# Row maxima of a fused attention kernel: in two halves of eight heads instead of one set of sixteen

### What does this kernel compute?

```python
x = L0_attn_X                                        # 16 x 256 x 128, float32
x = x + 0.5 * ffn(layernorm(x), w_gate, w_up, w_down)      # silu(gate) * up, fp4 grid
x = x + attn(layernorm(x), Wq, Wk, Wv, Wo, bo)             # A = softmax(mask(Q K^T / sqrt(8))); A V Wo + bo
x = x + 0.5 * ffn(layernorm(x), w_gate, w_up, w_down)
```

### What does the change do?

The row maxima are made, split, transposed and sent in two halves of eight heads. The S blocks go by groups of four heads, so that S0 to S5 cover heads 0 to 7. Each half is split into two bf16 parts instead of three: the upper half of the float32 word is read in place, and one subtraction writes the rest. `ns0` and `nm0` (heads 0 to 7) stand in the iteration of the scores, after S5 and S9; `ns1` and `nm1` (heads 8 to 15) where `nmS` and `nm` stood. ST0 waits for the first transfer and ST6 for the second. Two buffers of `nm` replace one. The diff, cut to its core:

```diff
+HALVES = 2
+HH = H // HALVES
+S_BLOCKS = [block for g in range(GROUPS) for block in ((0, HG * g, HG), (1, HG * g, 2), (1, HG * g + 2, 2))]
 PARTS = 3
 QROWS = PARTS * PARTS * D
-SROWS = QROWS + PARTS
+NM_PARTS = 2
+SROWS = QROWS + NM_PARTS
...
-    "S0 S1 S2 S3 S4 S5 S6 S7 S8 S9 S10 S11",
-    "nmS nm ST0 ST1 ST2 ST3 ST4",
+    "S0 S1 S2 S3 S4 S5 S6 S7 S8 S9 S10 S11 ns0 nm0",
+    "ns1 nm1 ST0 ST1 ST2 ST3 ST4",
...
 ATT_ORDER = """
-nmS ST5 S0 oT0 third  ST6 n0 S1  ST7 nm lnN S2 stack  ST8 S3 oT1 n1 AV0 AV1 bias
-ST9 oc0 xT S4  ST10 xTc lnS S5 yT  yTc ST11 lnA S6  ST0 lnE S7 wo qk c1
-ST1 wa S8  ST2 split S9 AV2 AV3  ST3 c2 oc1 sS S10 v  ST4 sA S11 sE
+ns1 ST5 S0 oT0 third  ST6 n0 S1  ST7 nm1 lnN S2 stack  ST8 S3 oT1 n1 AV0 AV1 bias
+ST9 oc0 xT S4  ST10 xTc lnS S5 yT  yTc ns0 ST11 lnA S6  ST0 lnE S7 wo qk c1
+ST1 wa S8  ST2 split S9 nm0 AV2 AV3  ST3 c2 oc1 sS S10 v  ST4 sA S11 sE
 """.split()
...
 NM_TURNS = ATT_UNROLL - 1
+NM_BUFFERS = 2
+FIRST_SCORES_AT = 4
...
-REST_SCORES = "S0 S1 S2 lnS S3 f.hT0 S4 lnA S5 f.hT1 S6 lnE S7 f.dn0 S8 f.dn1 S9 S10 S11"
+REST_SCORES = "S0 S1 S2 lnS S3 f.hT0 S4 lnA S5 f.hT1 S6 lnE S7 f.dn0 S8 ns0 f.dn1 S9 S10 nm0 S11"
...
-LAST_PROBS = "nmS ST5 oT0 n0  ST6 nm f.xq  ST7 oT1  ST8  ST9 n1  ST10  ST11 AV0 yT f.xr"
+LAST_PROBS = "ns1 ST5 oT0 n0  ST6 nm1 f.xq  ST7 oT1  ST8  ST9 n1  ST10  ST11 AV0 yT f.xr"
...
-        nm = sb("nm", [P, NT, H])
-        nm_rest = sb("nm_rest", [P, NT, H])
-        nm_parts = sb("nm_parts", [P, NT, PARTS, H], BF16)
-        nmT = sb("nmT", [PARTS * H, ATT_UNROLL, T], BF16)
+        nm = sb("nm", [P, NM_BUFFERS, HALVES, NT, NM_PARTS * HH])
+        nmT = sb("nmT", [NM_PARTS * HH, HALVES, ATT_UNROLL, T], BF16)
...
+        def nm_upper(s, half):
+            return nm[:, s % NM_BUFFERS, half].bitcast(BF16).rearrange("p j (w two) -> p j w two", two=2)[:, :, :, 1]
...
+            def load_nm(half):
+                heads = slice(HH * half, HH * half + HH)
+
+                def f(b, s, it):
+                    wait_apart(sp, taken["nm"], HALVES * b + half + 1, passed_sp)
+                    if not first(b, 1):
+                        wait_apart(sp, nm_loaded[half], 16 * b, passed_sp)
+                    sp.dma_start(q_stack[QROWS:SROWS, s, heads, :], nmT[:, half, s, :]).then_inc(nm_loaded[half], 16)
+                return f
...
+            def nm_copy(half):
+                def f(b, s, it):
+                    ps, done = wait_filled(f"nm{half}", b)
+                    if not first(b, NM_TURNS):
+                        act.wait_ge(nm_loaded[half], 16 * (b - NM_TURNS + 1))
+                    nc.scalar.copy(nmT[:, half, s, :], ps[0:NM_PARTS * HH, 0:P].bitcast(BF16)).then_inc(done, 1)
+                return f
...
             def row_max(c):
                 def f(b, s, it):
                     ps, done = wait_filled(f"S{c}", b)
-                    if c == 0 and not first(b, 1):
-                        dve.wait_ge(nm_step, 4 * (b - 1) + 2)
-                    j, h0, n = (0, 4 * c, 4) if c < 4 else (1, 2 * (c - 4), 2)
-                    nc.vector.tensor_reduce(nm[:, j, h0:h0 + n], ps[:, :].rearrange("p (h k) -> p h k", h=n), AX_X,
+                    if c == 0 and not first(b, NM_BUFFERS):
+                        dve.wait_ge(filled["nm"], HALVES * (b - NM_BUFFERS + 1))
+                    j, h0, n = S_BLOCKS[c]
+                    half, at = h0 // HH, h0 % HH
+                    nc.vector.tensor_reduce(nm[:, s % NM_BUFFERS, half, j, at:at + n], ps[:, :].rearrange("p (h k) -> p h k", h=n), AX_X,
                                             ALU.max, negate=True).then_inc(done, 1)
                 return f
...
+            def split_max(half):
+                def f(b, s, it):
+                    dve.wait_ge(taken["S"], CHUNKS * b + CHUNKS // HALVES * (half + 1))
+                    upper = nm_upper(s, half)
+                    nc.vector.tensor_tensor(upper[:, :, HH:], nm[:, s % NM_BUFFERS, half, :, 0:HH], upper[:, :, 0:HH], ALU.subtract).then_inc(nm_step, 1)
+                return f
...
             def scores(c):
 
-                j, h0, n = (0, 4 * c, 4) if c < 4 else (1, 2 * (c - 4), 2)
+                j, h0, n = S_BLOCKS[c]
...
+            def nm_transpose(half):
+                def f(b, s, it):
+                    ps, done = bank_for(f"nm{half}", b, it)
+                    if half and isinstance(b, int):
+                        keep_busy(ps, NM_BUSY.get(b, 0))
+                    wait_apart(pe, nm_step, HALVES * b + half + 1, passed_pe)
+                    o = ps[0:NM_PARTS * HH, 0:P].bitcast(BF16)
+                    for j in range(NT):
+                        last = nc.tensor.transpose(o[:, P * j:P * j + P], nm_upper(s, half)[:, j], ident_bf[:, :])
+                    last.then_inc(done, 1)
+                return f
...
             def scores_T(c):
...
-                    if c == 0:
-                        pe.wait_ge(nm_loaded, 16 * (b + 1))
+                    if c % (CHUNKS // HALVES) == 0:
+                        pe.wait_ge(nm_loaded[c // (CHUNKS // HALVES)], 16 * (b + 1))
```

More of the change, by code:

```diff
@@ L136 @@
 assert sorted(FFN_ORDER) == sorted(FFN_LAG) and sorted(FFN2_ORDER) == sorted(FFN2_LAG) and sorted(ATT_ORDER) == sorted(ATT_LAG)
-ATT_BANK = {"oT0": "at0", "oT1": "at0", "yT": "at0", "wo": "at0", "nm": "at1", "xT": "at1", "qk": "at1", "v": "at1"}
+ATT_BANK = {"oT0": "at0", "oT1": "at0", "yT": "at0", "wo": "at0", "nm0": "at1", "nm1": "at1", "xT": "at1", "qk": "at1", "v": "at1"}
 ATT_BANK.update({f"S{c}": f"s{c % 3}" for c in range(CHUNKS)})
@@ L142 @@
 AV_BANK = "ot0"
-SERIES = {k: (k, 0, 1) for k in ("xT", "qk", "v", "nm", "yT", "wo")}
+SERIES = {k: (k, 0, 1) for k in ("xT", "qk", "v", "yT", "wo")}
+SERIES.update({f"nm{n}": ("nm", n, HALVES) for n in range(HALVES)})
 SERIES.update({f"oT{j}": ("oT", j, NT) for j in range(NT)})
@@ L169, in bank_user_before, with place @@
     for back in range(it + 1):
-        for s in (earlier if back == 0 else users[::-1]):
-            if 0 <= it - back - ATT_LAG[s] < batches:
+        for s in sorted(users, key=lambda s: -place(s, it - back)):
+            if (back or place(s, it) < place(step, it)) and 0 <= it - back - ATT_LAG[s] < batches:
                 return s, it - back - ATT_LAG[s]
     return None
+def place(step, it):
+    return len(ATT_ORDER) if step == "nm0" and it == FIRST_SCORES_AT else ATT_ORDER.index(step)
 def first(b, n):
@@ L309, in macaron_kernel @@
         mask_q, mask_k = sb("mask_q", [MASK_ROWS, T], BF16), sb("mask_k", [MASK_ROWS, T], BF16)
-        ones = sb("ones", [PARTS, T], BF16)
+        ones = sb("ones", [NM_PARTS, T], BF16)
         half_power = sb("half_power", [P, NT])
@@ L435, in macaron_kernel @@
         parts_stored, stacks_loaded, bias_added = sem("parts_stored"), sem("stacks_loaded"), sem("bias_added")
-        nm_step, nm_loaded, masked, inv_ready = sem("nm_step"), sem("nm_loaded"), sem("masked"), sem("inv_ready")
+        nm_step, masked, inv_ready = sem("nm_step"), sem("masked"), sem("inv_ready")
+        nm_loaded = [sem(f"nm{n}_loaded") for n in range(HALVES)]
         stored = sem("stored")
@@ L481, in _ @@
             sp.dma_start(k_stack[QROWS:SROWS, :, :, :].rearrange("p s h t -> p (s h) t"),
-                         ones[:, :].unsqueeze(1).to_broadcast([PARTS, ATT_UNROLL * H, T])).then_inc(ones_stacked, 16)
+                         ones[:, :].unsqueeze(1).to_broadcast([NM_PARTS, ATT_UNROLL * H, T])).then_inc(ones_stacked, 16)
             for stack, rows, ready, steps in ((q_stack, mask_q, mask_q_ready, MASK_RUN + 1), (k_stack, mask_k, mask_k_ready, MASK_RUN + 2)):
@@ L505, in stack @@
                 sp.dma_start(q_stack[QROWS:SROWS, s].rearrange("p h t -> p (h t)").rearrange("p (n w) -> p n w", w=width),
[L506 to L515, removed]
+                             zeros_bf[0:NM_PARTS].rearrange("p h k -> p (h k)").unsqueeze(1)
+                             .to_broadcast([NM_PARTS, H * T // width, width])).then_inc(stacks_loaded, 16)
+            def load_nm(half):
[6 more added lines that the diff above has]
+                return f
+            sp_steps = {"stack": stack}
+            sp_steps.update({f"nm{n}": load_nm(n) for n in range(HALVES)})
+            att = Pipeline(ATT_ORDER, ATT_LAG, ATT_UNROLL, NB, sp_steps)
             att.peeled(range(att.start))
@@ L844, in _ @@
             nc.scalar.mul(wdT[0:KLAST, KT - 1, :], banks[7][0:KLAST, (KT - 1) * C:KT * C], 0.5).then_inc(wT_read, 1)
-            steps = {"lnN": a_norm, "xTc": a_x_copy, "c1": first_parts, "c2": second_parts, "v": v_copy, "nm": nm_copy, "yTc": y_copy}
+            steps = {"lnN": a_norm, "xTc": a_x_copy, "c1": first_parts, "c2": second_parts, "v": v_copy, "yTc": y_copy}
+            steps.update({f"nm{n}": nm_copy(n) for n in range(HALVES)})
             steps.update({f"ST{c}": exp(c) for c in range(CHUNKS)})
@@ L1141, in _ @@
                      "sE": lambda b, s, it: norm_variance(gln, b), "lnS": a_stats, "lnA": lambda b, s, it: norm_aggregate(aln, b),
```

(7 more changed lines are left out.)

### What does the profiler show before the change?

How to read it: one execution, slowest core, us unless ns; L and a number is a source line. 1 busy time by engine, 2 the same in 40 slices (tenths; PEclk the granted TensorE clock), 3 DMA queues, 4 the chain that set the end, 5 groups by cost and what they waited for, 6 DMA issues and landing times.

```text
span 474.9 us, 12583 instructions
## 1 busy us (share of the span) xinstructions
PE 398.1 (84%) x3510; PEld 287.8 (61%) x3518; DVE 417.4 (88%) x1132; ACT 318.4 (67%) x861; POOL 261.4 (55%) x494
## 2 busy tenths in 40 slices
PE   1769888988977999899889988889998768888886
PEld 0336566756764677676667666666554456656665
DVE  4999999999889989989888988888757999999994
ACT  4677888887634777777767777766762466666743
POOL 6565666564425767767667776655750443333331
PEclk9998999999999999999999999999799999999999
DMA  7887000002554554455444455540000000000001
GB/s 218 242 132 134 5 0 0 2 0 82 141 138 127 150 150 130 126 150 145 125 122 130 131 134 149 129 126 4 3 1 2 1 24 12 22 22 22 22 16 40
DMA packets 38441, 39.32 MB, mean 83 GB/s; under 512 B 1789, under 2 KB 35453, under 8 KB 36093
## 3 DMA queue, kind: packets, MB, share of 16 engines
q1 hardware_dynamic: 38397, 38.79, 31.3%
HBM read 21.91 MB, written 10.49 MB: 68 GB/s over the span
## 4 chain that ended last, share of the span: by engine, by line
PE 29%; issue 24%; DVE 19%; ACT 11%; DMA 10%; POOL 5%; ACTq 1%; POOLq 0%; DVEq 0%; SPq 0%
DMA q_stack<-nmT 10%; PE bank L1349 5%; PE bank L1376 5%; ACT probs L811 4%; PE bank L1316 3%; PE bank L1293 2%; PE bank L1380 2%; PE bank L1203 2%; DVE f_h L1042 2%; ACT hq_magic L688 2%; POOL hq_out L564 2%; DVE hq_normed L899 2%; PE bank L1154 2%; PE bank L1406 2%; PE bank L1204 2%
## 5 line engine op out<-in xcount | busy, mean ns | idle before, releaser
L1086 DVE TENSOR_REDUCE nm<-bank 128x2 f32<-128x512 f32 (+1 forms) x192 | 126.6, 682 | 21.2 <-PE bank L1316 18.7
L811 ACT ACTIVATE probs<-bank 128x512 f32<-128x512 f32 x192 | 109.4, 607 | 41.7 <-PE bank L1349 40.9
L640 POOL TENSOR_SCALAR_AFFINE_SELECT probs<-probs 128x256 f32<-128x256 f32 (+1 forms) x192 | 90.5, 485 | 62.3 <-ACT probs L811 59.9
L1349 PE MATMUL bank<-q_stack,k_stack 75*128 75x256 bf16 (+1 forms) x512 | 74.6, 250 | 16.3 <-DMA q_stack<-nmT 9.6
L1316 PE MATMUL bank<-k_stack,q_stack 127*128 127x256 bf16 (+1 forms) x512 | 73.2, 246 | 1.5 <-DVE nm L1086 1.5
L1349 PEld LDWEIGHTS bank<-q_stack,k_stack 75*128 75x128 bf16 x512 | 37.6, 98 | 35.8 <-ACT probs L811 14.7
L1203 PE MATMUL bank<-wguT,f_xT 128*128 128x352 f32 x128 | 52.4, 492 | 6.2 <-ACT f_xT L734 4.0
L1234 PE MATMUL bank<-wdT,f_hT 128*128 128x128 f32 (+1 forms) x384 | 53.4, 275 | 1.4 <-ACT f_hT L752 1.4
L1234 PEld LDWEIGHTS bank<-wdT,f_hT 128*128 128x128 f32 (+1 forms) x384 | 49.9, 192 | 6.5 <-issue 0.9
L741 ACT ACTIVATE f_silu<-bank 128x352 f32<-128x352 f32 x64 | 29.2, 456 | 30.6 <-PE bank L1204 30.4
L1204 PE MATMUL bank<-wguT,f_xT 128*128 128x352 f32 x128 | 48.7, 463 | 0.0
(11 more groups left out here) (152 smaller groups left out, 925.4 us busy)
## 6 DMA issues: line engine op xcount, KB each, us to landing
q_stack<-q_parts SPq DMA_DIRECT2D x16, 576.0 KB
k_stack<-k_parts SPq DMA_DIRECT2D x16, 576.0 KB
q_parts<-qk_parts SPq DMA_DIRECT2D x16, 192.0 KB, 2.1
k_parts<-qk_parts SPq DMA_DIRECT2D x16, 192.0 KB, 2.4
v_stack<-zeros_bf SPq DMA_DIRECT2D x1, 2048.0 KB, 10.5
k_parts<-qk_parts SPq DMA_DIRECT2D x16, 128.0 KB, 2.3
out_dram<-x_all SPq DMA_DIRECT2D x15, 128.0 KB, 1.8
q_stack<-mask_q SPq DMA_DIRECT2D x1, 1664.0 KB
```

The source lines that it names most:

```text
L640: nc.gpsimd.affine_select(out=v, in_=v, compare_op=ALU.is_ge, fill=0.0, base=0, pattern=[[0, heads], [1, P]], channel_multiplier=-1).then_ ...
L811: nc.scalar.activation(probs[:, c, :], ps[:, :], ACT.Exp, scale=SCALE).then_inc(done, 1)
L1086: nc.vector.tensor_reduce(nm[:, j, h0:h0 + n], ps[:, :].rearrange("p (h k) -> p h k", h=n), AX_X, ALU.max, negate=True).then_inc(done, 1)
L1349: last = nc.tensor.matmul(ps[:, w * n:w * n + w], k_stack[0:SROWS, s, HG * g + h, k0:k0 + P], q_stack[0:SROWS, s, HG * g + h, q0:T], start ...
```

### How long did it take before?

| what | before |
|---|---|
| time, median of 3 runs | 478.81 us (476.38 to 479.56) |
| span of the profiled execution | 474.9 us |
| TensorE matmul, busy | 398.1 us (84%) |
| VectorE, busy | 417.4 us (88%) |
| ScalarE, busy | 318.4 us (67%) |
| GpSimd, busy | 261.4 us (55%) |

### Did it help?

New time over old: 1.0108, so slower.

The changed kernel takes 482.33 us (median of 4 runs, 482.05 to 483.29), the kernel before in the same comparison 477.6 us (4 runs, 474.52 to 479.56). The ratio is 1.0108, 95% interval [1.0071, 1.0145]: about 1% slower, where 470 us and a gain were forecast. The profiled execution of the changed kernel took 482.31 us, with a span of 480.6 us (474.9 before).

What follows compares the result with a forecast made beforehand. No engine was taken as full in the attention stage: waits between engines and for the maxima's transfer hold a 13.57 us batch. A net 0.7 us over 13 batches gives 9 us, 478.8 to 470 us; 462 to 477 us, 8 times in 10.

Steps and rivals of the forecast that it cites:

- a wait on TensorE: At nm0, until VectorE finishes S8's maximum and the residual (0.68 us each) and frees qk's bank: some 0.4 us a batch lost.
- 0.93 us a batch won: TensorE's wait for the transfer of the row maxima, before the transposed scores, should go: 0.93 us a batch.
- 0.7 us net: Expected gain per batch in the attention stage, over 13 batches: 9 us, from 478.8 to 470 us.
- the prediction's strongest counter-case: TensorE stands the full 1.36 us at nm0, starving VectorE before S10: 484 us; slower by over 1% given 0.07.
- sending earlier: Halves sent over half of 13.57 us ahead of ST0 and ST6, longer than the transfer, so 0.93 us a batch goes.
- the split into two parts: VectorE's four splitting operations become two, some 0.45 us less; counted little because VectorE waits 1.3 us a batch.
- the transfer's own time: Transfer of the row maxima before ST0: 4.1 to 4.8 us in the chain, shorter than the new distances to ST0 and ST6.

### Why was the prediction wrong?

The change was forecast to win 9 us, to 470 us, and it lost about 5: 482.3 against 477.6 us, 1.1% slower.

**The main cause is a wait on TensorE, forecast at 0.4 us a batch and measured at 1.4 us.** The new step nm0 (the transposes of the first half's maxima) writes into the PSUM bank that held qk, the projection to queries and keys. That bank comes free only when VectorE has finished the row maximum of the score block S8 and, behind it, the residual of qk (qk less its first bf16 part). In the profile of the changed kernel TensorE stands 9.7 us in seven batches before those transposes. All that follows on TensorE stands with it: AV2 and AV3 (products of probabilities and values), ST3 (transposed scores) and S10 (the next scores for row maxima), so VectorE in turn waits 1.5 us for S10. With nm0 in another bank and nothing else changed the kernel took 468.2 us; with the bare wait put back into that kernel 483.9 us; with nm0 left in its bank but moved two places, behind AV2 and AV3, 470.2 us. So the wait in that place costs 12 to 16 us, about all of the loss and of the missing gain. By the Trainium skill (PSUM — Partial Sum Buffer, "Engine vs sequencer instructions") matmuls start and complete in program order; the trace agrees: AV2 starts at 237.62 us, right behind nm0 at 237.47.

**The step that failed is the size of that term.** The prediction set 0.93 us a batch won against 0.4 us lost to this wait, and counted 0.7 us net; the 0.2 us above the difference it did not itemise. It had both operations of the wait, 0.68 us each, and even named the outcome: the stand at its full 1.36 us and VectorE starved before S10, for 484 us. It took 0.4 us as likely without working it out. The trace of the kernel before has the place, and shows more: the maximum of S8, AV2 and the residual (start us, us, engine, line, operation):

```profile
...
217.28 0.69 DVE L1086 TENSOR_REDUCE nm<-bank 128x2 f32<-128x512 f32 x1 [0.45 <-PE bank L1316]
...
217.62 0.64 PE L1376 MATMUL bank<-probs,v_stack 128*32 128x256 f32 x8
...
217.89 0.68 DVE L1077 TENSOR_TENSOR qk_rest<-bank,qk_parts 128x512 f32<-128x512 f32 x1
...
```

TensorE comes to AV2, ahead of which nm0 was to stand, at 217.62 us; the residual ends at 218.57 us. So 0.95 us were open there, and 0.95 or 0.96 us in each of the eight batches between 190 and 290 us; with the 0.23 us that pass between residual and nm0 in the changed kernel, some 1.2 us. In the changed kernel it is a little more: when S8's scores are made (from 235.18 us), VectorE is still at the maximum of S7 (from 235.02 us) and has another sum of 0.41 us to do ahead of S8's. That the time came near the 484 us of the prediction's strongest counter-case is in part luck: that case had a batch 0.4 us longer, 0.8 us was measured (14.10 against 13.30 us), and 2.7 us came back behind the attention stage.

**The wait that the change removes was read rightly.** TensorE stood 0.93 us a batch for the transfer of the maxima; in the changed kernel that part is zero, and with the new stand out of the way 0.4 us of it (3.1 us in 100 us) are back. With the transfer sent to a spare tile in the kernel before, and no one waiting for it, the kernel took 470.8 us and a batch 12.48 instead of 13.30 us.

**Where the gain lies was read wrongly.** The prediction gave it to sending earlier and counted little of the split into two parts. Two parts alone, without halves, took the kernel before from 477.8 to 469.5 us, and TensorE's wait for the transfer from 6.9 to 2.2 us in 100 us. Two parts with halves, and nm0 out of qk's bank, took 468.2 us, so beside two parts the halves add nothing that can be told. Halves with three parts, and nm0 out of qk's bank, took 485.2 us, 7 us more than the kernel before, but with a new stand of 0.76 us a batch before nm0; what they would give without it is not known. With only the number of rows that are sent cut from three to two, and the four operations kept, the kernel took 472.3 us (ratio 0.9868 [0.9782, 0.9954]): the shorter transposes, copy and transfers give 2 to 10 us, and the share of the saved operations stays open.

**What lies under it is the traffic of the DMA queue.** In the kernel before the transfer of the maxima is issued 4.4 us behind the last of the transfers of the stacks (queries and keys, 1.1 MB), and lands within about 0.4 us of them. The queue also holds the next batch's store until the stacks have landed, 2.4 us a batch. Letting that store go first, one wait moved, brought the kernel before to 469.9 us, and with two parts as well to 464.2 us. The prediction took 4.1 to 4.8 us as the transfer's own time. By the Trainium skill (DMA: Bandwidth & Descriptors, "Queues, rings and completion order") each DMA engine consumes the descriptors of a queue in ring order; the landing times above agree. But no run here sent the maxima by another queue: whether their place in the queue delays them, or only that the stacks keep the DMA busy, is not shown.

Two other causes fall. The order of the blocks alone gave 477.6 us, ratio 1.0025 [0.9981, 1.0069]. The second copy on ScalarE stays in the kernels that took 468 to 470 us.

What stays open: a batch with halves takes 12.7 to 12.9 us in the two profiles of some 470 us where nothing waits for a transfer, and one without halves, with two parts and the early store, 12.4 us. The extra transposes and copy, and the tie of nm0 to VectorE's work in the middle of the batch, are candidates that were not separated. Nor is the cause of the 2.7 us behind the attention stage shown: from the last row maximum to the end the time went from 138.8 us to 136.1 us. In the kernel before TensorE stood 0.96 us for the last of the four splitting operations, up to 337.90 us, and its granted clock was 0.50 (1.2 GHz) from about 339 to 346 us; in the changed kernel the stand there is 0.27 us and the clock stays at 1.00 (2.4 GHz). Over all profiles the end took 138.7 to 140.0 us where the clock fell and 135.4 to 137.2 us where it did not. But the kernel of halves with three parts stood 0.92 us there and kept its clock, and no run took the clock apart from the rest.

### What carries over to other kernels?

When a step gets a new place in an in-order engine's list, size its wait from the operation that frees its bank: read from the trace when that operation ends and when the engine comes to the place. Then look at what stands behind the step: a stand of 1.4 us a batch cost the kernel 14 us here, and work that was ready (AV2 and AV3) moved ahead of it took 12 us of that away. When a small transfer seems slow, look at what was issued ahead of it in the same queue before sending it earlier. And take a change with two ideas apart: one of them alone was the better kernel.

### What was not expected of the hardware?

A transfer of 24 KB took 4.1 to 4.8 us from issue to its reader behind two transfers of 576 KB, and hardly delayed its reader (1.0 us in 100 us) when those were issued earlier by moving one wait. Sending two rows instead of three took the kernel from 477.3 to 472.3 us (ratio 0.9868 [0.9782, 0.9954]), although the three rows of one batch are 24 KB, cleared and sent once each, beside the 1.1 MB of the stacks; why so small a part of the bytes counts was not settled.
